# Moving turned inputs, projections, turned-back sums and output projection to the head of TensorE's round in a fused three-layer attention kernel

**Profiler page.** The page is one execution under the profiler, slowest core; times in us unless marked ns, Lnnn a source line. Parts: engine busy times, 40 slices in busy tenths (PEclk is TensorE's granted clock), DMA queues, the critical chain, the costliest instruction groups (busy, mean ns, idle before and its releaser), DMA issues.

```text
span 129.2 us, 4950 instructions; the slowest of 8 cores (127.7 to 129.2 us)
## 1 busy us (share of the span) xinstructions
PE 116.0 (90%) x1786; PEld 89.7 (69%) x1786; DVE 104.1 (81%) x259; ACT 93.7 (73%) x302; POOL 80.0 (62%) x187
## 2 busy tenths in 40 slices
PE   7799769999999999999999999999999999699950
PEld 7668547767666767667676777768676789599940
DVE  5293775699999999988899899898999897278872
ACT  1428597778898998979978888788878557567630
POOL 5231415424878787876768766786658419778642
PEclk9999999999999999999999999999999999999999
DMA  3899810000000000000000000000000000000111
GB/s 68 200 255 258 257 67 3 5 0 5 3 5 3 5 0 0 8 5 0 0 5 0 5 5 0 5 5 0 0 5 0 8 0 8 0 23 20 41 41 41
DMA packets 5389, 4.38 MB, mean 34 GB/s; under 512 B 363, under 2 KB 4854, under 8 KB 5366
## 3 DMA queue, kind: packets, MB, share of 16 engines
q1 hardware_dynamic: 5072, 3.94, 11.2%
q10 hardware_dynamic: 294, 0.14, 0.4%
HBM read 3.55 MB, written 0.52 MB: 32 GB/s over the span
## 4 chain that ended last, share of the span: by engine, by line
PE 54%; DVE 12%; issue 9%; ACT 9%; POOL 8%; DMA 3%; SPq 1%; ACTq 1%; POOLq 1%; DVEq 0%
PE score_banks L400 11%; PE pt_bank L414 7%; PE tail_bank L447 6%; PE ot_bank L434 5%; ACT OT L660 5%; DVE row_max L770 5%; PE proj_bank L360 5%; DVE shifted L778 4%; ACT Vx L638 3%; PE proj_bank L380 3%; DMA w_qv<-weights 3%; PE proj_bank L369 3%; PE score_banks L499 2%; PE score_banks L462 2%; PE ot_bank L344 2%
## 5 line engine op out<-in xcount | busy, mean ns | idle before, releaser
L969 POOL TENSOR_TENSOR Kx<-KT,own_head 128x256 f32<-128x256 f32 x47 | 28.0, 617 | 31.1 <-ACT KT L617 31.1
L770 DVE TENSOR_REDUCE row_max<-score_banks 128x16 f32<-128x1024 f32 x24 | 29.4, 1224 | 10.6 <-PE score_banks L400 10.4
L778 DVE TENSOR_TENSOR shifted<-score_banks,row_max 128x512 f32<-128x512 f32 x48 | 32.5, 685 | 0.8
L647 ACT ACTIVATE PT<-pt_bank 128x512 f32<-128x512 f32 x48 | 28.8, 601 | 2.9 <-PE pt_bank L414 2.9
L414 PE MATMUL pt_bank<-ident,shifted 128*128 128x128 f32 x192 | 29.6, 278 | 0.7 <-DVE shifted L778 0.5
L414 PEld LDWEIGHTS pt_bank<-ident,shifted 128*128 128x128 f32 x192 | 21.8, 143 | 2.0 <-DVE shifted L778 0.9
L638 ACT ACTIVATE Vx<-proj_bank 64x64 f32<-64x64 f32 x88 | 19.6, 223 | 0.8
L400 PE MATMUL score_banks<-Kx,QT 32*64 32x256 f32 x384 | 17.0, 410 | 0.8 <-DVE shifted L778 0.8
L434 PEld LDWEIGHTS ot_bank<-PT,Vx 128*18 128x18 f32 x768 | 11.2, 97 | 8.7 <-issue 8.5
L434 PE MATMUL ot_bank<-PT,Vx 128*18 128x64 f32 x768 | 15.4, 221 | 0.0
L660 ACT ACTIVATE OT<-ot_bank 128x256 f32<-128x256 f32 x24 | 9.2, 384 | 8.3 <-PE ot_bank L454 6.9
(11 more groups left out here) (119 smaller groups left out, 217.2 us busy)
## 6 DMA issues: line engine op xcount, KB each, us to landing
wide_rows<-wide SPq DMA_DIRECT2D x1, 704.0 KB, 9.2
xcT<-turned SPq DMA_DIRECT2D x1, 512.0 KB, 8.3
state<-x SPq DMA_DIRECT2D x2, 256.0 KB, 9.4
w<-weights SPq DMA_DIRECT2D x2, 256.0 KB, 9.2
out<-state SPq DMA_DIRECT2D x8, 64.0 KB, 1.5
w_kqv<-weights SPq DMA_DIRECT2D x1, 384.0 KB, 10.3
xcT<-turned SPq DMA_DIRECT2D x1, 256.0 KB, 5.1
w_qv<-weights SPq DMA_DIRECT2D x1, 128.0 KB, 4.0
```

Of the source, the lines that this page charges most:

```text
L647: nc.scalar.activation(PT[:, g.par, h, :, :].rearrange("p c q -> p (c q)"), pt_bank[:, :], ACT.Exp, scale=SCALE).then_inc(pt_ready[h], 1)
L770: nc.vector.tensor_reduce(row_max[:, g.par, :, :].rearrange("p g (r h) -> p (g r) h", h=OWN), every, AX.X, ALU.max).then_inc(max_ready, 1)
L778: nc.vector.tensor_tensor(shifted[:, g.par, h, :, :].rearrange("p (r h) k -> p r h k", h=OWN), scores(h), top.to_broadcast([P, 2, OWN, S]) ...
L969: last = nc.gpsimd.tensor_tensor(Kx[:, g.par, b, :, :], keys, own, ALU.mult)
```

**Timings so far.**

- Time, median of 3 runs: 131.46 us (131.46 to 131.8)
- The profiled execution's own time: 131.08 us
- Its span, slowest core / all cores: 129.2 us / 127.7 to 129.2 us
- Busy, share of the span: PE 90%, DVE 81%, ACT 73%, POOL 62%
- Chain of waits, by engine: PE 54%, DVE 12%, issue 9%, ACT 9%, POOL 8%, DMA 3%
- 46 to 68 us: busy of 22 us: PE 21.05, DVE 20.05, ACT 19.17, POOL 16.54
- 108 to 129 us: busy of 21 us: PE 15.05, DVE 13.86, ACT 11.13, POOL 13.73
- Loads, issue to landing: 64 KB of inputs 2.5 us, 128 KB of weights (`w_qv`) 4.0 us

**Computes.**

```python
# layer 0: relu on projections, mask by query row, the scale is 1/sqrt(8)
q, k, v = relu(x @ Wq + bq), relu(ctx @ Wk + bk), relu(ctx @ Wv + bv)
a = softmax(where(mask[:, None, :, None], q_ @ k_.T / sqrt(8), 1e-9))
x = layernorm(heads(a @ v_) + x) * gamma + beta
# layer 1: self-attention of x; layer 2: attention from x to ctx
...
q, k, v = x @ wq + bq, kv_in @ wk + bk, kv_in @ wv + bv
attn = softmax(q_ @ k_.T / sqrt(8)) @ v_
x = layernorm(x + (attn @ wo + bo)) * g + b
# feed-forward
x = layernorm(x + relu(x @ ff_w1 + ff_b1) @ ff_w2 + ff_b2) * g3 + b3
```

**Patch.** The transposed inputs of a later tile now go to the projection bank instead of the bank of the weighed sums, and the output projection to the bank of the turned-back sums instead of a score bank. TensorE's round is reordered: it begins with turning the inputs, the projections, turning back the sums of tile i-2 (before: of tile i-1, as the round's last work) and the output projection. VectorE, ScalarE and GpSimd do residual, moments, root, norm and bias of a tile one round earlier (i-3 and i-4 instead of i-4 and i-5), and the residual follows both shifts instead of standing between them. The value bias of layer 0 is added by one float32 matmul from a row loaded as it is; before, three bfloat16 parts were made by seven VectorE operations. The weights of queries and values of layer 0 are loaded apart, queries first; the opening scores tile 0 ahead of the keys of tile 1, with six more warm-up matmuls; the end lists of all engines are rearranged. Parts of the opening and end are cut here.

```diff
--- before.py
+++ after.py
-        lay_bias = sb("lay_bias", [P, P], BF16)
         tile_of = sb("tile_of", [P, TILES], BF16)
-        bias_row = sb("bias_row", [P, 3, P])
-        bias_high = sb("bias_high", [P, 2, P], BF16)
+        lay_bias = sb("lay_bias", [P, P])
...
-        TURNED_AT, IN_AT = 3 * P, 2 * P
-        Y_STRIP, Y_AT = 2, 2 * P
+        Y_AT, TURNED_AT, F_IN_AT, IN_AT = 2 * P, 3 * P, 2 * P, 3 * P
...
             sp.dma_start(xcT[:, 0, 1, :], turned_t[:, 0, 1, :]).then_inc(turned_loaded[0], 16)
+            sp.dma_start(w_qv0[:, 0, :], a["weights"][:, W_QV0:W_QV0 + D]).then_inc(w_q0_loaded, 16)
             sp.dma_start(mask_i[:, :], a["mask"].rearrange("(t q) -> t q", q=P)).then_inc(mask_loaded, 16)
-            sp.dma_start(w_qv0[:, :, :].rearrange("p m d -> p (m d)"), a["weights"][:, W_QV0:W_KQV])\
-                .then_inc(w_qv0_loaded, 16)
+            sp.dma_start(w_qv0[:, 1, :], a["weights"][:, W_QV0 + D:W_KQV]).then_inc(w_v0_loaded, 16)
...
             def turn_inputs(g):
 
                 wait_normed(pe, g.n - TILES)
+                pe.wait_ge(v_ready, g.n - 1)
                 if g.n > TILES:
                     pe.wait_ge(in_copied, g.n - TILES)
-                nc.tensor.transpose(ot_bank[:, IN_AT:IN_AT + P], state[:, g.tile, :], ident[:, :])\
+                nc.tensor.transpose(proj_bank[:, IN_AT:IN_AT + P], state[:, g.tile, :], ident[:, :])\
                     .then_inc(in_turned, 1)
...
             def project_values(g):
+                if g.n == 0:
+                    pe.wait_ge(w_v0_loaded, 16)
                 last = nc.tensor.matmul(v_at(g), kv_in(g), w_of(g, 2), start=True, stop=g.layer > 0)
                 if g.layer == 0:
                     if g.n == 0:
-                        pe.wait_ge(bias_laid, 3)
-                    last = nc.tensor.matmul(v_at(g), one[:, :].to_broadcast([P, P]), lay_bias[:, :],
+                        pe.wait_ge(b_v_loaded, 16)
+                    last = nc.tensor.matmul(v_at(g), ident[:, 0:1].to_broadcast([P, P]), lay_bias[:, :],
                                             start=False, stop=True)
...
-                if exists(g.n + 3) and Tile(g.n + 3).layer:
-                    pe.wait_ge(in_copied, g.n + 3 - TILES + 1)
-                elif not exists(g.n + 3):
-                    pe.wait_ge(f_copied, g.n + 3 - G + 1)
+                if g.n >= G - 2:
+                    pe.wait_ge(f_copied, g.n - G + 4)
...
+                    pe.wait_ge(an.z_ready, g.n - 1)
                 for h in range(2):
                     last = nc.tensor.transpose(tail_bank[:, h * P:(h + 1) * P], OT[:, g.par, h, :], ident[:, :])
                 last.then_inc(o_back, 1)
...
 
             def project_out(g):
 
                 pe.wait_ge(attn_copied, g.later() + 1)
-                pe.wait_ge(shift_ready[1], min(g.n + 4, G))
-                if g.later():
-                    pe.wait_ge(an.z_ready, g.n)
-                nc.tensor.matmul(score_banks[:, Y_STRIP, Y_AT:Y_AT + P], attnT[:, g.par, :], w_o[:, g.layer - 1, :],
+                if g.n == G - 2:
+                    pe.wait_ge(attn_ready, G)
+                elif g.n == G - 1:
+                    pe.wait_ge(an.z_ready, G - 1)
+                nc.tensor.matmul(tail_bank[:, Y_AT:Y_AT + P], attnT[:, g.par, :], w_o[:, g.layer - 1, :],
                                  start=True, stop=True).then_inc(y_done, 1)
...
             project_keys(Tile(0))
             warm_up(6)
             project_queries(Tile(0))
+            warm_up(6)
+            score(Tile(0))
             project_keys(Tile(1))
-            score(Tile(0))
             project_queries(Tile(1))
+            pe.wait_ge(ident_set, 1)
             project_values(Tile(0))
             project_values(Tile(1))
             project_keys(Tile(2))
             project_queries(Tile(2))
             project_values(Tile(2))
-            pe.wait_ge(ident_set, 1)
             turn_scores(Tile(0), 0)
             score(Tile(1))
             turn_scores(Tile(0), 1)
 
             for i in range(1, FFN_AT):
-                project_keys(Tile(i + 2))
-                project_queries(Tile(i + 2))
-                project_values(Tile(i + 2))
-                turn_scores(Tile(i), 0)
-                if i == 3:
-                    project_b_v()
-                if exists(i - 3) and Tile(i - 3).layer:
-                    project_out(Tile(i - 3))
-                score(Tile(i + 1))
-                weigh_values(Tile(i - 1))
                 if not exists(i + 3):
                     f_turn(0)
                 elif Tile(i + 3).layer:
                     turn_inputs(Tile(i + 3))
+                project_keys(Tile(i + 2))
+                project_queries(Tile(i + 2))
+                project_values(Tile(i + 2))
+                if exists(i - 2):
+                    turn_back(Tile(i - 2))
+                if exists(i - 3) and Tile(i - 3).layer:
+                    project_out(Tile(i - 3))
+                turn_scores(Tile(i), 0)
+                if i == 3:
+                    project_b_v()
+                score(Tile(i + 1))
+                weigh_values(Tile(i - 1))
                 if exists(i - 2) and Tile(i - 2).layer:
                     turn_attn(Tile(i - 2))
                 turn_scores(Tile(i), 1)
-                turn_back(Tile(i - 1))
 
             f_hidden(0)
+            turn_back(Tile(G - 4))
+            project_out(Tile(G - 5))
...
             def copy_inputs(g):
 
                 act.wait_ge(in_turned, g.n - TILES + 1)
-                act.wait_ge(projected, g.n - TILES + 1)
-                nc.scalar.activation(xcT[:, g.tile, 0, :], ot_bank[:, IN_AT:IN_AT + P], ACT.Identity,
+                act.wait_ge(projected, g.n)
+                nc.scalar.activation(xcT[:, g.tile, 0, :], proj_bank[:, IN_AT:IN_AT + P], ACT.Identity,
                                      bias=norm_b(g.layer - 1), scale=norm_g(g.layer - 1)).then_inc(in_copied, 1)
...
-                    act.wait_ge(f_turned, g.n + 4 - G + 1)
-                elif Tile(g.n + 4).layer:
-                    act.wait_ge(in_turned, g.n + 4 - TILES + 1)
-                if g.n - 1 >= TILES:
+                if g.n >= G - 3:
+                    act.wait_ge(f_turned, g.n - G + 5)
+                if G - 1 > g.n >= TILES + 1:
                     act.wait_ge(attn_turned, Tile(g.n - 1).later() + 1)
...
             for i in range(1, FFN_AT):
                 exponentials(Tile(i - 1), 1)
-                if exists(i - 5):
-                    norm(Tile(i - 5))
+                if exists(i - 4):
+                    norm(Tile(i - 4))
                 take_keys(Tile(i + 2))
                 take_queries(Tile(i + 2))
+                if not exists(i + 3):
+                    f_copy(0)
+                elif Tile(i + 3).layer:
+                    copy_inputs(Tile(i + 3))
                 exponentials(Tile(i), 0)
                 if i == 1:
                     take_values(Tile(2), 0)
...
                 take_values(Tile(i + 2), 0)
                 take_values(Tile(i + 2), 1)
                 copy_ot(Tile(i - 1))
-                if not exists(i + 3):
-                    f_copy(0)
-                elif Tile(i + 3).layer:
-                    copy_inputs(Tile(i + 3))
                 if exists(i - 2) and Tile(i - 2).layer:
                     copy_attn(Tile(i - 2))
...
             def invert(g):
                 dve.wait_ge(o_back, g.n + 1)
+                if TILES < g.n < G - 1:
+                    dve.wait_ge(y_done, Tile(g.n - 1).later() + 1)
                 nc.vector.reciprocal(inv_sum[:, g.par, :, :], outputs()[:, :, :, DH]).then_inc(inv_ready, 1)
...
-            lay_bias_parts()
             for i in range(0, G):
                 maxima(Tile(i))
                 if i == 4:
                     add_b_v()
                 shift(Tile(i), 0)
-                if exists(i - 4):
-                    attn_residual(Tile(i - 4))
                 shift(Tile(i), 1)
-                if exists(i - 5):
-                    norm(Tile(i - 5))
                 if exists(i - 2):
                     invert(Tile(i - 2))
+                if exists(i - 3):
+                    attn_residual(Tile(i - 3))
+                if exists(i - 2):
                     normalise(Tile(i - 2))
+                if exists(i - 3):
+                    moments(an, i - 3)
                 if exists(i - 4):
-                    moments(an, i - 4)
-                    mean(an, i - 4)
-
-            attn_residual(Tile(G - 4))
-            moments(an, G - 4)
-            mean(an, G - 4)
-            norm(Tile(G - 5))
+                    norm(Tile(i - 4))
+                if exists(i - 3):
+                    mean(an, i - 3)
+
+            invert(Tile(G - 2))
+            attn_residual(Tile(G - 3))
+            normalise(Tile(G - 2))
+            moments(an, G - 3)
+            norm(Tile(G - 4))
+            mean(an, G - 3)
...
                 if i == 2:
                     add_shifts()
+                if exists(i - 3):
```

(134 more changed lines are left out.)

**Forecast.** TensorE was taken to bound the steady stretch, busy 21.05 of 22 us. Steady rounds minus 2.0, opening minus 0.9 plus 0.4, end minus 1.3 sum to minus 3.8 us: 127.7 us, 125.2 to 131.0 in 8 of 10 cases.

**Effect.** New time over old: 0.919, so faster.

The kernel after takes 121.02 us (median of 4 runs, 120.56 to 122.77) beside 131.55 us for the kernel before: a ratio of 0.919, with a 95% interval of 0.9162 to 0.9217. It is faster by 10.5 us, far more than the 3.8 us forecast, and the time lies outside the stated range.

What follows compares the result with a forecast made beforehand.

Steps and rivals of the forecast that it cites:

- The steady round: Rounds 5 to 21: of 0.16 us TensorE idle before the turned-back sums, 0.12 us saved in each of 17 rounds, minus 2.0 us.
- The mechanism: Steady round: turning back a tile copied a round earlier removes TensorE's wait for ScalarE's copy of the weighed sums, 0.16 us.
- VectorE's room: Steady stretch: VectorE, busy 20.05 of 22 us, is close behind TensorE and leaves room for about 0.16 us a round.
- The opening: Query weights loaded alone and earlier land at least 1 us sooner, minus 0.9 us; float bias matmul, plus 0.4 us.
- The float bias matmul: Opening: about half of 0.53 us instead of 0.11 us, three times on the chain, plus 0.4 us.
- The end: Chain lies on GpSimd; one tile's root and bias move into the loop, and TensorE has room: minus 1.3 us.
- The way to the other side: Steady round: inputs copied before exponentials delay the values TensorE awaits; costing 0.3 us a round, kernel 133.0 us; slower: chance 0.15.

**Why the prediction was wrong.**

**The main cause.** The change took two waits out of each of TensorE's rounds, not one. In the kernel before, ScalarE ended its round with two copies behind each other, that of the weighed sums and that of the turned inputs, and TensorE's next round needed both: the first for the turned-back sums, the second for the keys. The second ended last. The change uses the sums a round later, and it turns the inputs at the head of the round and copies them in the middle of ScalarE's, through the projection bank instead of the bank of the sums. All eight cores show a round of 3.62 us instead of 4.07 us, over 19 rounds 68.8 us instead of 77.3 us. Each of three parts undone alone gave most or all of it back: with the turned-back sums at the end of the round again the kernel took 129.5 us, with the inputs copied last on ScalarE 132.1 us, with the inputs in the old bank 130.1 us. The kernel before with only the turned-back sums moved took 133.7 us, slower than it was. Two parts of the change were not undone by themselves: the residual and norm a round earlier, and the output projection in another bank. The first three of these runs kept both and lost the gain, so they are not enough; by the order of the calls the inputs can't be turned at the head of the round unless their norm is made a round earlier.

**The steady round (forecast minus 2.0 us, measured minus 8.4 us).** This is the step that failed. It took the 0.16 us of idle time ahead of the turned-back sums as the whole price of the wait, and trimmed it to 0.12 us a round. The measured gain was 0.44 us a round over 19 rounds, and about 0.52 us in the rounds of 4.11 us. Two parts of it were missed. The turned-back pair adds 0.44 us to the chain of waits behind a wait and 0.22 us without one, so the wait also cost 0.22 us that counted as busy. And the keys matmul behind it took 0.40 us instead of 0.22 us because it was itself waiting for the copy of the inputs, which ended at 62.38 us; its weight load began at 62.43 us. On the chain of waits both looked like work. With 0.16 + 0.22 + 0.18 the sum would have been 0.56 us for such a round of 4.11 us, and the pieces of a full round without waits indeed add up to 3.54 us.

**The mechanism.** That the wait of the turned-back sums for their copy would go was right, but as the whole of the cause it was wrong: taken away alone it turned into 0.52 us of idle time ahead of the keys.

**VectorE's room.** The forecast held that VectorE, busy 20.05 of 22 us, left room for about 0.16 us a round. Its own numbers say more: 1.95 us free in 22 us are 0.36 us in a round of 4.11 us, with 3.75 us busy. And even that was no firm floor: in the kernel after VectorE is busy 21.53 of 22 us at rounds of about 3.6 us, some 3.5 us a round. The same residual that took 0.28 us of VectorE between the two shifts takes 0.24 us behind them. What else made it shorter wasn't tested.

**The opening (forecast minus 0.9 plus 0.4 us, measured about minus 1.2 us by the medians).** The direction and the cause held: the weights of the first queries landed at 3.3 to 5.4 us on the eight cores instead of 5.6 to 6.5 us, and with the old loads and order put back alone, the kernel took 121.93 instead of 121.02 us. The gain is uneven. On the slowest core of the profiled execution the mask, now issued later, landed 5.00 us after its issue and held the first queries to 6.99 us, and its opening took 25.4 us, longer than on any core before; on core 6 the first queries came at 5.59 us. The float bias matmul was sized too small. The forecast took half of the 0.53 us that the chain showed for a value projection, but that piece, recorded as two, is one float32 matmul. One float bias matmul cost 0.43 us where TensorE is slow, against 0.11 us for the bfloat16 one, and 0.24 us elsewhere.

**The end (forecast minus 1.3 us, measured minus 0.8 us).** These are the engine tables of the end, core 2 before and core 6 after (stretch, its length, then the busy time of TensorE, its weight loads, VectorE, ScalarE and GpSimd):

```profile
101.60:129.20 27.60, 21.27 (x269) 19.09 (x253) 18.83 (x70) 14.73 (x48) 17.16 (x42) 0.99 0.07 21
90.40:117.30 26.90, 21.19 (x269) 19.12 (x253) 18.86 (x70) 14.60 (x47) 15.78 (x38) 1.00 0.08 22
```

GpSimd's busy time fell from 17.16 to 15.78 us, near the amount expected, but TensorE's stayed at 21.2 us, and the six costliest lines of the chain there are now TensorE's. So only about 60% of it reached the time. No run here undid the end alone; this is read from the two traces.

**The way to the other side.** The fear was that copying the inputs ahead of the exponentials would delay the values that TensorE's round then waits for. It didn't come: the profile lists no wait of TensorE between 24 and 88 us on core 6. It is near, though. With the turned-back sums at the end of the round or right behind the inputs, the chain of waits runs through ScalarE's copies of the values, 0.22 us each, and on to the copy of the sums. The 133.0 us named for this case doesn't follow from its terms: 0.3 us lost in each of 17 rounds, with the steady gain gone and the rest of the forecast kept, give 131.5 + 5.1 - 1.8 = 134.8 us.

**What to carry to other kernels.**

An engine's wait costs more than the idle time that the chain of waits shows: compare what the instruction behind the wait adds to the chain with what the same instruction adds elsewhere, and the difference belongs to the wait. Before counting on the removal of a wait, look which release comes next in the same round; a piece that runs twice as long as its equals is a sign of a second wait hidden behind the first. Where two engines meet in a shared bank, the order of calls and the choice of bank are one decision: here the new order with the inputs in the old bank made rounds of 4.11 us, and the new banks with the inputs copied at ScalarE's old place rounds of 4.24 us, against 4.07 us before and 3.62 us with both.

**What the hardware showed that was not expected.**

- A pair of 128x128 float transposes adds 0.22 us to the chain in a running stream of TensorE work and 0.44 us directly behind a wait, even where the wait itself is about 0.1 us. The pair's own record changes little, 0.38 us in the stream and 0.44 us behind the wait: in the stream its first 0.16 us run beside the end of the work ahead of it, and a wait takes that overlap away. The Trainium skill, "TensorE: Matmul & The Clock Gate", section "Step-by-step: what each phase is for", says that weight loads are pulled ahead of matmuls in flight. The traces agree: in a running stream the loads of the pair start at 63.83 us for a pair that starts at 63.94 us (core 6 of the kernel after), while the matmul ahead of it is still running, and behind the wait they start at 62.08 us for one that starts at 62.09 us (core 2 of the kernel before).

```profile
63.94 0.38 PE L444 MATMUL tail_bank<-ident,OT 128*128 128x128 f32 x2
```

```profile
62.09 0.44 PE L447 MATMUL tail_bank<-ident,OT 128*128 128x128 f32 x2 [0.17 <-ACT OT L660]
```

- The same projection, one matmul recorded as two, adds 0.43 us to the chain on one core (at 9.73 us) and 0.22 us on another (at 7.38 us) of the same execution of the kernel after, and on the slow core it stays so until about 13.5 us, while both cores' granted clock reads 1.00 there. The slow core was the one whose mask landed last, at 6.69 us. But waiting for the mask doesn't explain it: core 2 stood idle for 1.46 us until its mask had come, and then took 0.22 us for the same projection, while core 0, whose mask held up nothing, was slow until about 9.9 us. What made a core slow stays open. It makes the openings differ by more than the landings do: between the two cores below the mask's matmul differs by 1.4 us and the end of the opening by 3.9 us.

```profile
9.73 0.43 PE pt_bank L365 x2
...
10.80 0.43 PE pt_bank L382 x2
```

```profile
7.38 0.22 PE pt_bank L365 x2
...
7.94 0.24 PE pt_bank L382 x2
```

The first two lines are the chain of waits of the slowest core, the other two that of core 6, with the queries of tile 1 (L365) and the float bias of tile 0 (L382).
